# Second attention with its row maxima transposed two products later, and routing that picks the top eight per tile: prediction and finding

**Profiler page.** How to read it: one execution, slowest core, us unless ns; L and a number is a source line. 1 busy time by engine, 2 the same in 40 slices (tenths; PEclk the granted TensorE clock), 3 DMA queues, 4 the chain that set the end, 5 groups by cost and what they waited for, 6 DMA issues and landing times. The chain is left out here.

```text
span 2488.3 us, 35462 instructions
## 1 busy us (share of the span) xinstructions
PE 2027.9 (81%) x11666; PEld 765.0 (31%) x11666; DVE 1528.3 (61%) x2365; ACT 1253.6 (50%) x1831; POOL 1302.1 (52%) x852
## 2 busy tenths in 40 slices
PE   3999999999999857999848888898874206999970
PEld 1222222222222223444312222222213103666640
DVE  5555555555555257776457777777733744777657
ACT  3666665677775344554325666666654003555430
POOL 2666666766666625666241223222213475888860
PEclk8999999999999978999978999999995557999995
DMA  2122221222220181000022322233202005777748
GB/s 98 40 74 62 77 62 44 62 66 74 65 74 23 36 238 51 1 1 1 1 58 44 61 56 47 58 59 60 57 13 74 1 1 174 222 225 228 227 144 338
DMA packets 176983, 204.97 MB, mean 82 GB/s; under 512 B 52502, under 2 KB 124694, under 8 KB 174656
## 3 DMA queue, kind: packets, MB, share of 16 engines
q1 hardware_dynamic: 153712, 163.97, 23.7%
q0 software_dynamic: 17408, 33.67, 4.2%
q10 hardware_dynamic: 5712, 5.45, 0.7%
HBM read 159.55 MB, written 59.93 MB: 88 GB/s over the span
## 5 line engine op out<-in xcount | busy, mean ns | idle before, releaser
L657 DVE TENSOR_REDUCE a_negmax<-a_ps_max 128x2 f32<-128x1024 f32 x256 | 312.3, 1220 | 226.8 <-PE a_ps_max L467 226.8
L1085 DVE TENSOR_REDUCE a_negmax<-a_ps_max 128x1 f32<-128x512 f32 x512 | 333.5, 684 | 120.3 <-PE a_ps_max L933 116.6
L1032 ACT ACTIVATE a_probs<-a_ps_st 128x512 f32<-128x512 f32 x512 | 289.1, 596 | 198.5 <-PE a_ps_st L954 196.2
L591 ACT ACTIVATE a_probs<-a_ps_st 128x1024 f32<-128x1024 f32 x256 | 262.2, 1024 | 208.6 <-PE a_ps_st L487 208.6
L427 POOL TENSOR_TENSOR a_added_up<-a_added_up,a_probs 128x1024 f32<-128x1024 f32 x128 | 301.3, 2354 | 29.7 <-ACT a_probs L591 27.4
L498 PE MATMUL a_ps_o<-a_probs,a_values 128*64 128x512 f32 x1024 | 276.2, 618 | 0.0
L427 POOL TENSOR_TENSOR a_added_up<-a_probs 128x1024 f32<-128x1024 f32 x64 | 150.3, 2349 | 227.4 <-ACT a_probs L591 227.4
L933 PE MATMUL a_ps_max<-a_k_st,a_q_st 96*128 96x512 f16 x512 | 202.4, 396 | 10.2 <-DVE a_negmax L1085 7.0
L954 PE MATMUL a_ps_st<-a_q_st,a_k_st 97*128 97x512 f16 x512 | 197.6, 388 | 8.3 <-DMA a_q_st<-a_max_rows 2.5
L43 PE MATMUL s_gu<-s_xT,s_gu_h 128*128 128x384 f16 x768 | 188.9, 328 | 1.9 <-DVE s_xT L2192 1.9
L650 DVE SCALAR_TENSOR_TENSOR a_qk_l<-a_ps_misc,a_qk_h 128x512 f16<-128x512 f32 x122 | 84.4, 692 | 136.9 <-ACT a_qk_h L574 136.9
(11 more groups left out here) (415 smaller groups left out, 4331.1 us busy)
## 6 DMA issues: line engine op xcount, KB each, us to landing
s_raw<-in_guT SPq DMA_DIRECT2D x32, 768.0 KB, 5.0
a_inverse<-a_dram_inverse SPq DMA_DIRECT2D x128, 128.0 KB, 2.9
m_y_tok<-f_nothing SPq DMA_DIRECT2D x16, 1024.0 KB, 10.2
c_yg<-m_y_tok SPq DMA_DIRECT2D x16, 1024.0 KB, 8.1
a_ctx_in<-in_ctx SPq DMA_DIRECT2D x32, 256.0 KB, 3.0
a_w_raw<-in_wgT SPq DMA_DIRECT2D x32, 256.0 KB, 3.0
a_w_raw<-in_wuT SPq DMA_DIRECT2D x32, 256.0 KB, 3.1
a_w_raw<-in_wdT SPq DMA_DIRECT2D x32, 256.0 KB, 2.8
```

The lines of the kernel that those rows point to most:

```text
L591: act.activation(probs[:, s % RING, :, :], ps_st[:, :, :], ACT.Exp).then_inc(exped, 1)
L657: dve.tensor_reduce(negmax[:, v % 2, :, i % KD], ps_max[:, :, :], AX.X, ALU.max, negate=True).then_inc(maxed, 1)
L1032: act.activation(probs[:, s // HG % 3, s % HG, :], ps_st[:, s % 2, :], ACT.Exp, scale=DH1 ** -0.5).then_inc(exped, 1)
L1085: dve.tensor_reduce(negmax[:, g % 2, at:at + 1], ps_max[:, i % 2, :], AX.X, ALU.max, negate=True).then_inc(maxed, 1)
```

**Old kernel.**

| what | value |
|---|---|
| median of three runs | 2494.79 us (2490.64 to 2502.39) |
| profiled execution | 2490.1 us, span 2488.3 us |
| PE busy in the span | 2027.9 us (81%) |
| DVE, ACT, POOL busy | 1528.3, 1253.6, 1302.1 us |
| second attention, steps | from about 1302 us to 1850 us |
| routing, first block | from about 1876 us to 1921 us |
| routing, second block | from about 1922 us to 2058 us |

**Task.**

```
x = x + L0_xattn(layernorm(x), ctx)     # 8 heads of 64 rows
x = x + L0_ffn(layernorm(x))            # ternary weights
x = x + L1_xattn(layernorm(x), ctx)     # 8 heads of 16 rows, rotary
x = x + L1_ffn(layernorm(x))            # 32 experts, top 8
```

```
logits  = x @ gate_weight.T                      # 2048 tokens x 32
probs   = softmax(logits);  top, idx = top_k(probs, 8)
weights = top / max(sum(top), 1e-12)
# the last four of the eight choices are rerouted to the best of
# the first four where their similarity is at least 0.5
```

**Patch.** Second attention: the maximum products run 26 steps ahead instead of 24, and the transposition of a group is issued after the second maximum product of the next group instead of after the last of its own. Both together leave it at r = 7 and r = 23. `keep_rows` stands two maxima later in DVE's list, which is the same step as before. The four projections go to r = 12, 15, 18 and 21, `norm` to r = 3, `input_highs` to r = 6, and the two `rotated_high` to r = 18 and 24.

Routing: DVE's part of the first block is written out instead of a loop. After it has copied a tile's logits, DVE takes the largest eight and their indices from the logits themselves; after every fourth tile it makes the one-hot, the count and the mask of four tiles (`count_four`). The fixing of the similarity diagonal and the table of bases move to the second tile of that block. In the second block the softmax of the chosen eight is formed after the first slots have gone to POOL.

```diff
-    AHEAD = 24
+    AHEAD = 26
-    AT_TILES = {16: 0, 18: 1, 20: 2, 22: 3}
+    AT_TILES = {12: 0, 15: 1, 18: 2, 21: 3}
...
-                if i % 16 == 15:
-                    transpose_maxima(i // 16)
+                if i % 16 == 1 and i > 1:
+                    transpose_maxima(i // 16 - 1)
...
-                if r == 8 and n + 2 < B:
+                if r == 6 and n + 2 < B:
                     input_highs(n + 2)
-                if r in (21, 25) and n + 2 < B:
-                    rotated_high(n + 2, r == 25)
+                if r in (18, 24) and n + 2 < B:
+                    rotated_high(n + 2, r == 24)
...
-                if i % 16 == 2 and i > 16:
+                if i % 16 == 4 and i > 16:
                     keep_rows(i // 16 - 1)
...
-                if r == 5 and n + 2 < B:
+                if r == 3 and n + 2 < B:
                     norm(n + 2)
...
+                def choose(n):
+                    dve.wait_ge(logit_done, n + 1)
+                    dve.tensor_scalar(logits[:, n, :], ps_l[:, n % 2, 0:E], 1 / WS, None, ALU.mult).then_inc(logit_kept, 1)
+                    dve.wait_ge(logit_kept, n + 1)
+                    dve.max(top[:, n, :], logits[:, n, :]).then_inc(chosen, 1)
+                    dve.wait_ge(chosen, 2 * n + 1)
+                    dve.max_index(idx[:, n, :], top[:, n, :], logits[:, n, :]).then_inc(chosen, 1)
+
+                def count_four(n):
+                    tiles, choices = slice(n - 3, n + 1), slice(K * (n - 3), K * (n + 1))
+                    dve.wait_ge(chosen, 2 * n + 2)
+                    link(dve.tensor_copy(idxf[:, choices], idx[:, tiles, :].rearrange("p t k -> p (t k)")))
+                    link(dve.tensor_tensor(onehot[:, choices, :], iota[:, :].unsqueeze(1).to_broadcast([P, 4 * K, E]),
+                                           idxf[:, choices].unsqueeze(2).to_broadcast([P, 4 * K, E]), ALU.is_equal))
+                    link(dve.tensor_reduce(place[:, tiles, :], oh[:, tiles, 0:SEL, :].rearrange("p t k e -> p t e k"), AX.X, ALU.add))
+                    last = dve.tensor_copy(mask[:, 0, tiles, :], place[:, tiles, :])
...
+                for n in range(T):
+                    norm(n)
+                    if n == 1:
+                        dve.wait_ge(sim_in, 64)
+                        link(dve.tensor_tensor(simd[:, :], sim_flat, ident32[:, :], ALU.mult))
...
+                    if n > 1:
+                        choose(n - 2)
+                    if n > 2 and n % 4 == 2:
+                        count_four(n - 3)
+                choose(T - 2)
+                choose(T - 1)
+                count_four(T - 1)
```

More of the change, by code:

```diff
@@ L1639, in route @@
         empty = sb("empty", [P, 2 * E * CAP // P], U32)
+        top = sb("top", [P, T, K], F32)
+        idx = sb("idx", [P, T, K], U32)
+        idxf = sb("idxf", [P, T * K], F32)
+        onehot = sb("onehot", [P, T * K, E], F32)
+        oh = onehot[:, :, :].rearrange("p (t k) e -> p t k e", k=K)
+        place = sb("place", [P, T, E], F32)
+        mask = sb("mask", [P, 2, T, E], BF16)
+        base = sb("base", [P, E], F32)
+        chosen, masked, prepared = sem("chosen"), sem("masked"), sem("prepared")
         const_in, sim_zero, sim_in, id_set, table_zeroed, pool_set = (sem(n) for n in (
@@ L1752, in _, with link, norm @@
[L1752 to L1756, removed]
+                at = [0]
+                def link(ins):
+                    at[0] += 1
+                    ins.then_inc(prepared, 1)
+                    dve.wait_ge(prepared, at[0])
+                def norm(n):
+                    need(dve, split, n - 1)
+                    dve.tensor_scalar(xn[:, n % 2, :], x_all[:, n, :], mv[:, n, 0:1], rstd[:, n, :], ALU.subtract, ALU.mult).then_inc(normed, 1)
@@ new lines, in choose @@
+                def choose(n):
[13 more added lines that the diff above has]
+                    last = dve.tensor_copy(mask[:, 0, tiles, :], place[:, tiles, :])
+                    if n == T - 1:
+                        last.then_inc(masked, 1)
@@ new lines, in _ @@
+                sim_flat = simb[:, :, :].rearrange("p k e -> p (k e)")
+                for n in range(T):
[3 more added lines that the diff above has]
+                        link(dve.tensor_tensor(simd[:, :], sim_flat, ident32[:, :], ALU.mult))
+                        link(dve.tensor_tensor(sim_flat, sim_flat, simd[:, :], ALU.subtract))
+                        link(dve.tensor_tensor(sim_flat, sim_flat, ident32[:, :], ALU.add))
+                        link(dve.tensor_scalar(base[:, :], iota[:, :], float(CAP), None, ALU.mult))
+                    if n > 1:
+                        choose(n - 2)
+                    if n > 2 and n % 4 == 2:
+                        count_four(n - 3)
@@ L1859, in _ @@
[L1859 to L1873, removed]
-                link(dve.tensor_reduce(place[:, :, :], oh[:, :, 0:SEL, :].rearrange("p t k e -> p t e k"), AX.X, ALU.add))
@@ L1876, in _ @@
-                dve.tensor_copy(mask[:, 0, :, :], place[:, :, :]).then_inc(masked, 1)
                 dve.sem_inc(oh_ready, 1)
-                link(dve.tensor_reduce(ssum[:, :], top[:, :, :], AX.X, ALU.add))
-                link(dve.tensor_scalar(ssum[:, :], ssum[:, :], 1e-12, None, ALU.max))
-                link(dve.reciprocal(rs[:, :], ssum[:, :]))
-                link(dve.tensor_tensor(weights[:, :, :], top[:, :, :], over(rs[:, :], K), ALU.mult))
+                dve.tensor_tensor(probs[:, :, :], logits[:, :, :], top[:, :, 0:1].to_broadcast([P, T, E]), ALU.subtract).then_inc(exp_in, 1)
@@ L1882, in _ @@
+                dve.tensor_tensor(top_d[:, :, :], top[:, :, :], top[:, :, 0:1].to_broadcast([P, T, K]), ALU.subtract).then_inc(exp_in, 1)
                 dve.wait_ge(counted, 1)
@@ L1887, in _ @@
                 dve.tensor_copy(slot8[:, :, 0:SEL], v4(slot_f[:, :])).then_inc(slots_made, 1)
+                dve.wait_ge(exp_done, 1)
+                link(dve.tensor_reduce(ssum[:, :], expd[:, :, :], AX.X, ALU.add))
+                link(dve.reciprocal(rs[:, :], ssum[:, :]))
+                link(dve.tensor_tensor(top_d[:, :, :], top_e[:, :, :], over(rs[:, :], K), ALU.mult))
+                link(dve.tensor_reduce(ssum[:, :], top_d[:, :, :], AX.X, ALU.add))
+                link(dve.tensor_scalar(ssum[:, :], ssum[:, :], 1e-12, None, ALU.max))
+                link(dve.reciprocal(rs[:, :], ssum[:, :]))
+                link(dve.tensor_tensor(weights[:, :, :], top_d[:, :, :], over(rs[:, :], K), ALU.mult))
                 for g in range(T // 4):
```

35 lines of the change are left out of this document (9 added, 26 removed).

**Estimate beforehand.** PE was taken as nearest to the bound in the second attention, and logits, mask, slots, scatter as the routing's path. Gains of 23 + 6 = 29 us gave 2461 from the profile, 2466 from the median; forecast 2463 us, range 2438 to 2482.

**Effect.** Faster: a run takes 0.78% less time than it did.

The changed kernel takes 2475.6 us (median of 8 runs, 2471.6 to 2490.2); the kernel before, run beside it, 2496.9 (8 runs). The ratio is 0.9922, 95% interval 0.9901 to 0.9943: 19.5 us faster. A second set gave 0.993 (0.9903 to 0.9958). The forecast was 2463 us, some 32 us off the first median of 2494.8; about 60% of that came.

The account below looks back on a forecast made before the run.

Parts of the forecast that it names:

- the attention's term: Second attention: shorter images and stage ends together save 23 us, bounds 5 to 51.
- the forecast case: Whole kernel: a time from 2448 to 2476 us, given 55%.
- the second rival: Second attention: late POOL sum and stack of k cost 1 us an image; 2479 us, 2474 to 2489; 17%.
- The stalls that go: PE in the second attention: transposition waits (1.4 us at r = 7, 0.9 at r = 23) and projection waits (1.2) vanish.
- (c): Second attention: PE's score s+2 waits for ACT's exponential s, until 0.65 us after that exponential's start.
- (b): Second attention: PE's maximum product i+2 waits for DVE's reduction i, released 0.75 us after that reduction's start.
- The copies at r = 6: ACT's two copies (1.03 us) delay exponential 7, so score 9 waits; about 0.2 of the 1.4 us at r = 7 remains.
- The stack of k: SP's transfers land about 1429.1; the product at r = 6 loses 2.2 us of cover, 0.1 to 0.3 us remaining hidden.
- rival of the ring: Second attention: reciprocal at r = 26, SP's queue and r = 6 close 32.5 us; 4 us more gives 2505; 5%.
- The ends of the stage: Second attention: image 14 gains 1.9 us, image 15 gains 1.0, extra maxima and bare steps cost 1.
- The routing: First block: path after last logits 14.9 us shorter, loop 8.7 slower; net gain 6 us, bounds -3 and 12.
- The diagonal's operations: Routing loop on DVE: the similarity's diagonal, 1.3 us, ahead of the third norm, was to cost 0.5 us.

Follow-up runs that it names:

- the second profile: The changed kernel profiled once more, unaltered; ratio 0.993 to the kernel before, span 2462.8 us.
- the stack early: Changed kernel with SP's queue reordered so spill and stack of k go ahead of the spreading of the inverse; ratio 0.9884.
- each single repair: Changed kernel with either the stack of k earlier in SP's queue (ratio 0.9884) or ACT's two copies at r = 7 (ratio 0.9899).
- with both: Changed kernel with the stack of k earlier in SP's queue and ACT's two copies at r = 7; ratio 0.9865.
- The version with all edits: Changed kernel plus five second-attention reorderings, the routing count split between norm and logits, and the diagonal behind the mask; 2433.6 us, ratio 0.9742.

**Why the prediction was right, and where it was off.**

Right in sign and within its range; 12.6 us too low, nearly all of it the attention's term: alone it gave 0.39%, 9.7 us, for 23. That 2475.6 still falls into the forecast case, 2448 to 2476, is a matter of 0.4 us, and it falls as well into the 2474 to 2489 of the second rival.

*The stalls that go*: both kinds are gone from the waits, as said. By (c) and (b) PE is held 0.44 us at r = 21 and 0.65 at r = 25. Of these the sum (1.2 + 0.9 - 0.4 - 0.4 = 1.3) had the first as 0.4 and nothing for the second; the 0.4 that it had for r = 12 did not come. Behind r = 12 the image gained 1.2 us, forecast 1.3: the size is right partly because these two cancel.

*The copies at r = 6*: the mechanism was right, its place was hidden. It binds as soon as the stack of k is early (0.82 us, score 9), and then 0.24 us are left of the stall at r = 7, forecast 0.2.

*The stack of k* is the step that failed. "the remaining 0.1 to 0.3 us hide behind the copies' wait at r = 9" had it the wrong way round: 1.0 us was left, and the copies hid in it. The size that was off is the landing: I had taken 4.0 us from the issue at 1425.09; the product went 4.98 us behind the same issue (1424.97 to 1429.95). What I had counted from the first transfer's issue holds from the third's, which comes 0.85 us later. My rival of the ring even gave 32.5 us; I filed it as "as long as the image I forecast", to count from 4 us more. It was the bound already: 32.55 for 32.3 in the image, 3 us in the sum.

*The ends of the stage*: image 14 was to gain 1.9 us, but the product at r = 6 waits there too; it gained 0.4 in the second profile and lost 1.1 in the first, behind a fall of the clock. Only with the stack early it took 28.8 in place of 30.4. The two images ahead of the table's stage were to gain 3 us and gave nothing sure: from ACT's first copy of the attention to the residual of image 0 it was 106.7 us before, 107.4 and 104.6 after. So the stage's 20 us, less 3 for the stack of k and 1.5 for image 14, are about the 16 of the second profile.

*Not in the sum*: late landings that now reach PE, and falls of the granted clock behind them (below), 1 to 3 us a case. They are the rest between the 16 us of the second profile, with next to nothing of either, and the 11 of the first.

*The routing*: the loop's counts came to 2.5 us each in the timeline, as taken (2.7 by the run with one count at the end); the late row store (1.8) was not foreseen; the path behind the last logits lost 16.6 us, 14.9 forecast, since the next block came 0.4 us behind, not 1.95. Sum 7.2 for 6. The diagonal's operations stretched beside POOL (1.12 us at 1872.69 above; such a one took 0.29 in the earlier trace rows), which the sum had at their old length. The one-hot did not: 1.23 us. By the Trainium skill's rule (GPSIMD Engine Reference, 1. Specifications) it could have, and no subtraction fell on it: the one before had ended at 1888.08, ahead of its start at 1888.15.

Of the rivals, the one of POOL's sum and the stack of k came nearest (2479): its cause was half true. The stack of k cost 0.25 us an image and not 1; POOL's sum held PE only in single images, behind a late landing.

**What to carry to other kernels.**

When a stall goes, close the loop before adding up gains: follow the latest transfer from the work that starts it to the work that needs it, add the work between, and compare the sum with the new period. Two waits side by side show as one, and each single repair measures as next to nothing (0.25 and 0.0 us here, 1.0 with both); test them together. Work put into a loop's "idle" time is hidden only where the next thing in that engine's queue is waiting anyway: between norm and logits the same count cost 0.6 us (42.5 - 40.8, by three), behind the choice 2.5.

**Not expected of the hardware.**

Behind a stall of PE the granted clock sometimes fell to its lower level in mid-attention (from the residual of image 0 on; ahead of it and at the attention's end it is low for a while in every kernel here: 0.50 from 1303 to 1323, from 1361 to 1367 and from 1856 to 1872 us in the kernel before). The changed kernel around its stall of 1.15 us at 1792.49 (columns as in the earlier trace rows; the column behind POOL is the granted clock):

```profile
1782.00:1793.00 11.00, 9.39 (x58) 3.05 (x59) 8.56 (x15) 6.59 (x12) 1.27 (x1) 1.00 0.65 104
1793.00:1796.00 3.00, 2.98 (x15) 0.56 (x13) 2.58 (x5) 1.74 (x3) 0.00 (x0) 0.78 0.03 3
1796.00:1798.00 2.00, 2.00 (x8) 0.54 (x5) 0.56 (x1) 0.73 (x2) 0.00 (x0) 0.50 0.00 0
```

From 1.00 (the 2.4 GHz level) to 0.50 (1.2 GHz), with PE busy all the while. The image took 31.5 us, in the second profile 29.9 without a fall; 0.3 of the difference is the longer stall, so the fall cost about 1.3 us. There were eleven such falls in eight of the profiles, each at a stall of 1.15 to 2.5 us or within 2.3 us of its end. Other stalls of the same length had none: that of 2.03 us at 1537.34 above, and those of 1.22 us in each image of the kernel before. The version with all edits, where PE hardly stands still, had none either. What decides was not tried.
